# Transformer layer with a mixture of experts on 8 cores: left-over row blocks given to single-block experts, scatters of token numbers spread over two blocks

### What is the reference?

```python
# x: (8, 2048, 1024); D = 1024, I = 4096, E = 8 experts, 2 per token
x = layernorm(x + attention(x))            # 16 heads of 64, RoPE, causal
logits = relu(xf @ Wr1 + br1) @ Wr2 + br2
gates = softmax(logits)
tg, ti = top_k(gates, 2)
tg = softmax(tg / 2)
out = silu(xf @ Ws1 + bs1) @ Ws2 + bs2     # the shared expert, every row
for e in range(8):
    h = silu(xf @ We1[e] + be1[e]) @ We2[e] + be2[e]
    w = sum(tg * (ti == e), axis=-1)
    out = out + w[:, None] * h
x = layernorm(x + out)
```

### What does the change do?

The count of blocks of an expert with exactly one block is raised by one, in order of experts, as long as the sum of all counts plus the number of earlier such experts is below 23 (`nbw`, new, on VectorE in shared block 1). The 32 scatters are issued one at a time, three per pair of slots, from the fifth pair of shared block 1 to the end of block 2, each behind a wait for TensorE.

```diff
+    nbw = keep("nbw", 24, F32)
...
-        for n in range(KS - 1):
-            pool.wait_ge(h_mm, l1_unit(n, 15) + 1)
-            if n == 2:
-                pool.wait_ge(idx_rdy, 1)
-                pool.wait_ge(tl_zero, 16)
-                for k in range(2):
-                    for t in range(16):
-                        pool.indirect_dma_start(
-                            out=tld, out_offset=bass.IndirectOffsetOnAxis(dst_i[k][:, t:t + 1].bitcast(U32), 0),
-                            in_=tokid[:, t:t + 1], in_offset=None).then_inc(sct_done, 16)
+        pool.wait_ge(idx_rdy, 1)
+        pool.wait_ge(tl_zero, 16)
+        scattered = 0
+        for n, i in [(1, i) for i in range(5, 8)] + [(2, i) for i in range(8)]:
+            for c in (1, 3, 0):
+                if c:
+                    pool.wait_ge(h_mm, l1_unit(n, 4 * i + c) + 1)
+                elif i >= 1:
+                    wait_l2(pool, n, i - 1)
+                else:
+                    wait_l2(pool, n - 1, 7)
+                if scattered < 32:
+                    k, t = divmod(scattered, 16)
+                    pool.indirect_dma_start(
+                        out=tld, out_offset=bass.IndirectOffsetOnAxis(dst_i[k][:, t:t + 1].bitcast(U32), 0),
+                        in_=tokid[:, t:t + 1], in_offset=None).then_inc(sct_done, 16)
+                    scattered += 1
...
+            dve.tensor_scalar(nbw[:, 0:8], nbs[:, 8:16], 1.0, 1.0, ALU.is_equal, ALU.mult).then_inc(sl_s, 1)
+            dve.reduce_sum(nbw[:, 8:9], nbs[:, 8:16], axis=AX.X).then_inc(sl_s, 1)
+            dve.wait_ge(sl_s, 2)
+            dve.tensor_tensor(nbt.rearrange("p (e i) -> p e i", e=8),
+                              bass.AP(nbw, 0, [[24, 128], [0, 8], [1, 8]]), lt88,
+                              ALU.mult).then_inc(sl_s, 1)
+            dve.wait_ge(sl_s, 3)
+            dve.reduce_sum(nbw[:, 16:24], nbt.rearrange("p (e i) -> p e i", e=8), axis=AX.X).then_inc(sl_s, 1)
+            dve.wait_ge(sl_s, 4)
+            dve.tensor_scalar(nbw[:, 16:24], nbw[:, 16:24], nbw[:, 8:9], float(NB), ALU.add,
+                              ALU.is_lt).then_inc(sl_s, 1)
+            dve.wait_ge(sl_s, 5)
+            dve.tensor_tensor(nbw[:, 16:24], nbw[:, 16:24], nbw[:, 0:8], ALU.mult).then_inc(sl_s, 1)
+            dve.wait_ge(sl_s, 6)
+            dve.tensor_tensor(nbs[:, 8:16], nbs[:, 8:16], nbw[:, 16:24], ALU.add).then_inc(sl_s, 1)
+            dve.wait_ge(sl_s, 7)
```

More of the change, by code:

```diff
@@ L249, in build_nc @@
     P0 = XT0 + 32768
-    A0 = P0 + 9248
+    A0 = P0 + 9344
     END = 229344
@@ L427, in build_nc @@
     rt_exp = sem("rt_exp")
+    sl_s = sem("sl_s")
     idx_rdy = sem("idx_rdy")
@@ L798, in _ @@
         fetch_shared(15)
-        for n in range(KS - 1):
-            pool.wait_ge(h_mm, l1_unit(n, 15) + 1)
-            if n == 2:
-                pool.wait_ge(idx_rdy, 1)
-                pool.wait_ge(tl_zero, 16)
-                for k in range(2):
-                    for t in range(16):
-                        pool.indirect_dma_start(
-                            out=tld, out_offset=bass.IndirectOffsetOnAxis(dst_i[k][:, t:t + 1].bitcast(U32), 0),
-                            in_=tokid[:, t:t + 1], in_offset=None).then_inc(sct_done, 16)
+        pool.wait_ge(idx_rdy, 1)
[15 more added lines that the diff above has]
+                    scattered += 1
+        assert scattered == 32
         convert(len(conv_seq))
```

### What did one profiled run look like?

One profiled execution on the slowest core, in us unless ns is written; L12 is line 12 of the kernel. 1 busy time (PEld: TensorE's weight loads), 2 busy tenths in 40 slices (PEclk: granted clock), 3 DMA queues, 4 the chain that ended last, 5 costly groups with the idle time before them and its releaser, 6 DMA issues.

```text
span 2569.4 us, 42590 instructions; the slowest of 8 cores (2516.0 to 2569.4 us)
## 1 busy us (share of the span) xinstructions
PE 2330.3 (91%) x16148; PEld 1438.0 (56%) x16148; DVE 539.1 (21%) x844; ACT 823.3 (32%) x1368; POOL 862.8 (34%) x885
## 2 busy tenths in 40 slices
PE   6999999869985997667999999869999999999997
PEld 3444443326553664444666666546666766666664
DVE  2565655651110000000000000000000000000364
ACT  2566667534311221111222222212222222222222
POOL 4555544641021032212333333313333333331342
PEclk9999999989997998888999999989999999999999
DMA  9989885477111299998115938995179981115863
GB/s 165 127 101 114 108 108 91 137 216 238 34 34 33 42 175 196 184 189 176 34 34 101 189 90 146 191 187 130 35 127 207 165 181 34 41 36 199 281 212 129
DMA packets 110851, 334.95 MB, mean 130 GB/s; under 512 B 51776, under 2 KB 52160, under 8 KB 88640
## 3 DMA queue, kind: packets, MB, share of 16 engines
q0 software_dynamic: 78576, 255.91, 54.3%
q1 hardware_dynamic: 32080, 76.32, 8.7%
HBM read 917.65 MB, written 83.93 MB: 390 GB/s over the span
## 4 chain that ended last, share of the span: by engine, by line
PE 83%; another core or an unknown queue 5%; issue 4%; DVE 3%; DMA 2%; ACT 1%; POOL 1%; DVEq 0%; SPq 0%; ACTq 0%; POOLq 0%
PE pS L1131 33%; PE pP L1113 23%; PE pC L1113 11%; PE pP L949 4%; PE pC L1047 2%; PE pS L1017 2%; PE pM L1051 2%; PE pP L926 2%; PE pP L985 1%; DMA xst<-x 1%; DVE sumS L1373 1%; PE pM L1146 1%; DMA rows<-x 1%; PE pS L1029 1%
## 5 line engine op out<-in xcount | busy, mean ns | idle before, releaser
L1131 PE MATMUL pS<-wsl,hb 128*128 128x512 bf16 x3968 | 901.2, 382 | 31.8 <-DMA wsl<-w2r,iw 29.9
L1113 PE MATMUL pP<-xT,wsl 128*128 128x256 bf16 x5296 | 667.4, 278 | 83.1 <-issue 35.3
L1131 PEld LDWEIGHTS pS<-wsl,hb 128*128 128x128 bf16 x3968 | 389.0, 98 | 465.1 <-issue 49.4
L1113 PEld LDWEIGHTS pP<-xT,wsl 128*128 128x128 bf16 x5296 | 524.5, 100 | 183.3 <-issue 94.7
L1255 ACT ACTIVATE hb<-pP,b1e 128x256 bf16<-128x256 f32 x491 | 232.5, 474 | 721.1 <-PE pP L1113 674.9
L1113 PE MATMUL pC<-xT,wsl 128*128 128x256 bf16 x2640 | 356.0, 280 | 18.7 <-DMA wsl<-w1r,iw 11.3
L1227 ACT ACTIVATE et<-pS,cst 128x1024 bf16<-128x1024 f32 (+1 forms) x320 | 297.8, 983 | 170.0 <-PE pS L1029 86.6
L825 POOL DMA_INDIRECT wsl<-w1r,iw x161 | 159.2, 989 | 471.0 <-PE pP L1113 264.6
L1113 PEld LDWEIGHTS pC<-xT,wsl 128*128 128x128 bf16 x2640 | 263.3, 100 | 68.9 <-issue 22.3
L825 POOL DMA_INDIRECT wsl<-w2r,iw x161 | 159.1, 988 | 363.9 <-PE pS L1131 336.4
L1255 ACT ACTIVATE hb<-pC,b1e 128x256 bf16<-128x256 f32 x245 | 116.2, 474 | 375.4 <-PE pC L1113 347.0
(11 more groups left out here) (157 smaller groups left out, 1340.0 us busy)
## 6 DMA issues: line engine op xcount, KB each, us to landing
wsl<-cvs POOLq DMA_DIRECT2D x32, 1024.0 KB
ysd<-yev SPq DMA_DIRECT2D x46, 512.0 KB
cvs<-w1r POOLq DMA_DIRECT2D x8, 1024.0 KB, 16.7
cvs<-w2r POOLq DMA_DIRECT2D x8, 1024.0 KB, 17.3
cve<-w1r POOLq DMA_DIRECT2D x8, 1024.0 KB, 14.4
cve<-w2r POOLq DMA_DIRECT2D x8, 1024.0 KB, 13.7
rows<-x SPq DMA_DIRECT2D x16, 512.0 KB, 5.9
x2d<-rows SPq DMA_DIRECT2D x16, 512.0 KB, 3.6
```

The lines of the kernel that those rows point to most:

```text
L1113: mm = pe.matmul(ring[q % 3][:, 0:256], w[:, c * 1024 + k * 128:c * 1024 + k * 128 + 128], xT[:, k * S + col0:k * S + col0 + 256], start=( ...
L1131: mm = pe.matmul(pS[t][:, nn * 512:nn * 512 + 512], h[:, kc * 256 + t * 128:kc * 256 + t * 128 + 128], w[:, kc * 1024 + nn * 512:kc * 1024 ...
```

### How fast was the old version?

| | |
|---|---|
| time, median of 3 runs | 2562.26 us (2561.97 to 2902.32) |
| profiled execution, its own time | 2570.95 us |
| its span (core 1, the slowest) | 2569.4 us |
| spans of cores 0 to 7 | 2557.8, 2569.4, 2549.3, 2560.5, 2540.9, 2527.2, 2537.4, 2516.0 us |
| mean granted TensorE clock, die 0 / die 1 | 0.968 / 0.977 |
| TensorE busy | 2330.3 us (91%) |
| VectorE, ScalarE, GpSimd busy | 539.1, 823.3, 862.8 us |
| DMA queue q0, share of 16 engines | 54.3%, 255.91 MB |

### What did the forecast say?

The prediction took TensorE to bound the kernel while its weights are there, with losses at late loads and the scatter burst. It summed 2562 - 143 - 35 = 2384 us, said 2388, range 2365 to 2440 us.

### Faster or slower?

Run time went down by 5.8%.

| | before | after |
|---|---|---|
| time, median | 2562.95 us (4 runs, lowest 2561.97, highest 2902.32) | 2413.27 us (2410.53 to 2416.68, 4 runs) |
| ratio | | 0.9415 (95% interval 0.9399 to 0.9431) |
| span of the slowest core | 2569.4 us, core 1 | 2415.1 us, core 5 |
| core 1 | 2569.4 us | 2385.2 us |
| core 5 | 2527.2 us | 2415.1 us |

In some executions of a kernel one die is slowed as a whole (the 2902.32 us are one); ratios, and the times given for the experiments, leave these out.

What follows compares the result with a forecast made beforehand.

Steps and rivals of the forecast that it cites:

- Loads of weights bound TensorE behind single-block experts: Expert blocks, 900 to 1220 and 1540 to 1860 us: loads get too little time, losing 103 and 45 us.
- Three such experts, two early and one late, and enough left-over blocks for all: Routing: three experts with one block expected, each given a left-over block; if the last gets none, about 45 us stay.
- About 143 of 148 us come back: Expert blocks: left-over blocks moved to one-block experts give the next load a second block time, recovering about 143 us.
- a load takes at least 91 us at 184 GB/s and has 108 us: Expert loads: 16.8 MB at the full DMA engines' rate, against two block times of about 54 us each.
- the stretch from 1860 us: Later expert blocks: also load experts, at DMA share 0.72, and were said to lose nothing.
- The scatters cost 43 us, and 5 to 10 after: Scatters at 746.9 to 785.1 us: they cost TensorE 43 us; spread singly over two blocks, 35 us come back.
- work queued in TensorE between two scatters: Shared blocks with spread scatters: the reason given why they would cost only 5 to 10 us.
- the 178 of the sum: Whole kernel: the forecast saving, 143 us from the loads and 35 us from the scatters, taken from 2562 us.

### Why was the prediction nearly right, and which term was too large?

The main cause, 120 of the 150 us: the fixed 23 blocks contain left-over ones, and giving them to the three experts that own one block gives the load of the next expert a second block time, without one more matmul. With this part alone, the scatters left in one burst, the kernel took 2437 to 2448 us, ratio 0.954, 120 us saved. The other some 31 us come from spreading the 32 scatters of token numbers. With the left-over blocks given to experts with several blocks, beside the spread scatters, it took 2532.7 us, no less than with the scatters spread alone (2528 us).

- *Loads of weights bound TensorE behind single-block experts.* Right: such blocks took 91 to 106 us instead of 56.5, and these blocks went.
- *Three such experts, two early and one late, and enough left-over blocks for all.* Right, on all eight cores: the long blocks stood behind experts 0, 1 and 4, and none over 67 us is left.
- *About 143 of 148 us come back.* This is the step that missed. On core 5, the last core in the profiled execution, the stretch of 22 expert blocks fell from 1389 to 1280 us, 109 us; on core 1 to 1260, 129 us. 22 blocks of 56.5 us would be 1243, so core 5 had lost 146 us, as forecast, and still loses 37 where about 5 were expected: 18 in blocks 0 and 1 (next point) and 19 behind later loads. Under it lay that a load takes at least 91 us at 184 GB/s and has 108 us; the bound was taken for the size. The 108 us were short of the truth too, which did no harm: 54 us a block counts 384 matmuls and leaves out the 16 transposes of the gathered rows, and the traces show 56.5. But the 184 GB/s contained the stores and gathers of the rows, and these move 34 to 35 GB/s also where no expert is loaded (the `GB/s` line below, slices 20, 21 and 29). What is left for weights is about 184 - 34 = 150 GB/s, and 16.8 MB take 112 us. Two blocks take 113 us (2 x 56.5), so a small difference in rate decides whether a load fits, as the windows below this list show. With two of sixteen slots left out of the loads, every stall from block 2 on was gone on all cores and the kernel took 2395 to 2399 us. That the stretch from 1860 us lost nothing before the change was rightly read, but there the loads just fitted: a load at 182 GB/s is 148 net of the rows, some 113 us.
- *Nothing was set aside for the first expert.* Its load has to start while the last shared block runs and after the change it still makes blocks 0 and 1 take 66.5 and 64.9 us instead of 56.5 on the slowest core, 18 us together; part of this had been there before (core 5: 59.8 us for block 0) and part had been hidden in the stall of the next.
- *The scatters cost 43 us, and 5 to 10 after.* Right in size: with the scatters spread and nothing else the kernel was 1.2% faster, some 31 us (35 were forecast); in the profiled pair the slowest core copies the rows of its first expert block at 880 instead of 925 us, 45 us. Spread, they cost 0 to 10 us a core. The reason given for that, work queued in TensorE between two scatters, was not tested. But the loss was not a property of core 1, from which the sum was made. It falls mainly on the cores of one die: cores 0 to 3 in the profile of the kernel before (144 to 195 matmuls in the 55 us of the burst; of the others two kept 289 and 312, two 363 and 365), and cores 4 to 7 on another chip, with the kernel before as well as with the left-over blocks moved.
- *One core stands for the kernel.* The sum was made on core 1, the time is that of the last of eight. In the profiled pair core 1 gained 184 us (2569.4 to 2385.2), near the 178 of the sum, and core 5 112 us; but these are single executions. In the four executions of the changed kernel core 1 took 2385.2 to 2411.1 us and core 5 2387.5 to 2415.1, and the last core was 5, 6, 4 and 1 in turn, at 2409.0 to 2415.1 us. So the nearness of 184 to 178 is partly luck, and which core is last is not fixed.

The rate that the profile before gives for its 40 slices, core 1 (34 and 35 where TensorE works on and no expert is loaded):

```profile
GB/s 165 127 101 114 108 108 91 137 216 238 34 34 33 42 175 196 184 189 176 34 34 101 189 90 146 191 187 130 35 127 207 165 181 34 41 36 199 281 212 129
```

Four of the seven later loads of the changed kernel on core 5, the first 110 us from when the first slot was free (of experts 1, 2, 4 and 7):

```profile
975.00:1085.00 110.00, 104.72 (x751) 71.72 (x749) 5.35 (x8) 29.56 (x62) 36.84 (x38) 1.00 0.99 174
1088.00:1198.00 110.00, 108.13 (x771) 73.97 (x772) 7.92 (x12) 29.06 (x61) 38.64 (x39) 1.00 0.96 184
...
1549.00:1659.00 110.00, 105.33 (x749) 72.17 (x748) 6.64 (x11) 28.85 (x61) 37.63 (x38) 0.99 0.97 179
...
2005.00:2115.00 110.00, 110.00 (x789) 75.61 (x787) 7.92 (x12) 30.50 (x64) 39.12 (x40) 1.00 0.96 182
```

Net of 34 GB/s of rows these are 140, 150, 145 and 148 GB/s, and 16.8 MB would take 120, 112, 116 and 113 us, an estimate that takes the rows' 34 GB/s as unchanged. TensorE, with 113 us to spend, is busy for only 104.72 and 105.33 us of 110 where the load takes 120 and 116, and for all of it in the last. Why the rate differs from load to load was not tried.

On the length of a load the Trainium skill has a figure: the page "DMA: Bandwidth & Descriptors", section "Bandwidth", says that with both cores of an HBM domain streaming each gets about half of the domain, some 358 GB/s. As an estimate from that page, the 31.5 MB that a load reads (14 slots in f32, 2 in bf16) would take 88 us. The trace does not agree: by the rates above the load takes about 112 to 120 us with the DMA engines at a share near 1, and the measurement decides.

Why many tiny transfers halt TensorE is not settled. What the runs show is that 32 indirect transfers of 128 numbers each, one every 1.2 us, do it, reads and writes alike, near or 512 bytes apart, mainly on one die, with the DMA engines at a share of 0.02. No wait of the program is involved; the idle time is put down to "issue", and in the worst of it the matmuls come one by one, some 3.4 us apart, where 381 in 55 us are one every 0.14. Core 1 before, TensorE in the burst:

```profile
784.30 0.37 PE L1113 MATMUL pP<-xT,wsl 128*128 128x256 bf16 x1 [2.99 <-issue]
787.66 0.37 PE L1113 MATMUL pP<-xT,wsl 128*128 128x256 bf16 x1 [2.99 <-issue]
791.05 0.37 PE L1113 MATMUL pP<-xT,wsl 128*128 128x256 bf16 x1 [3.01 <-issue]
794.44 0.37 PE L1113 MATMUL pP<-xT,wsl 128*128 128x256 bf16 x1 [3.02 <-issue]
```

The delay of TensorE's own instruction stream would be one reading, but it was not tested. The Trainium skill, page "Runtime: NRT & Kernel Launch", section "Instruction fetch mechanics", says that an engine's instructions are fetched by a DMA queue of their own in blocks of 16 KiB, 256 instructions. The profile before has such a queue (`q8 instruction`: 137 packets, 2.24 MB, so 16 KB each). By that rule alone gaps would come once in 256 instructions; the trace does not agree, with a gap of about 3 us at every matmul in these lines.

### What carries over to other kernels?

Where the number of blocks is fixed by the worst case, the blocks left over are free time for loads: put them where a load has too little time, not at the end. Take the rate of a load net of what flows beside it, and compare it with the time it has: 116 to 120 us against 113 are a stall, though 91 against 108 looked like room. Do not send dozens of tiny indirect transfers in one burst while TensorE works; one every 2 us or so, tied to TensorE's progress, cost at most 10 us in all. With several cores, a sum made on the core that was last before is not yet the time: look at the spread of the others, and of one core between executions (up to 28 us here), since the last of them sets it.

### What did the runs show of the hardware?

- A burst of 32 indirect transfers of 128 four-byte numbers, which together use 2% of the DMA engines, takes TensorE from 381 to about 126 to 198 matmuls per 55 us and its granted clock to 0.66 to 0.80, on the four cores of one die. The other die ran 335 to 384 in that window with the same program, except in the profile of the kernel before, where two of its cores kept 289 and 312. The die was the same for every kernel on a chip. Numbers 512 bytes apart (491 to 556 matmuls in 110 us against 750 to 764) and reads (126 to 172 in 55 us) do it too.
- The granted clock follows the idling: 0.90 over the 320 us in which TensorE was busy for 246 us, 0.99 when it was busy for 308 us.
